# A Haar transform of the second image pair moved from GpSimd to TensorE as products with plus and minus the identity

**Profile.** How to read it: one execution, slowest core, us unless ns; L and a number is a source line. 1 busy time by engine, 2 the same in 40 slices (tenths; PEclk the granted TensorE clock), 3 DMA queues, 4 the chain that set the end, 5 groups by cost and what they waited for, 6 DMA issues and landing times.

```text
span 149.8 us, 2610 instructions; the slowest of 8 cores (147.5 to 149.8 us)
## 1 busy us (share of the span) xinstructions
PE 113.9 (76%) x882; PEld 81.3 (54%) x882; DVE 114.1 (76%) x298; ACT 66.3 (44%) x142; POOL 50.9 (34%) x67
## 2 busy tenths in 40 slices
PE   0000101999897698979999898998989899999991
PEld 0000101767685376656776576555656666667880
DVE  1389789858799699799676779958997751486793
ACT  3002050001632302275878758647565797722360
POOL 2337928982980605022603600000233071112000
PEclk9999999999999959999999999999999999999999
DMA  4989300600174788684375465106000000000007
GB/s 120 237 256 344 134 2 0 125 15 0 34 220 105 207 195 233 191 217 121 94 180 156 139 178 154 61 19 193 2 4 2 0 9 0 0 0 0 7 11 269
DMA packets 13394, 15.86 MB, mean 106 GB/s; under 512 B 2116, under 2 KB 10436, under 8 KB 13252
## 3 DMA queue, kind: packets, MB, share of 16 engines
q1 hardware_dynamic: 13284, 15.67, 37.3%
q10 hardware_dynamic: 96, 0.02, 0.1%
HBM read 10.34 MB, written 4.19 MB: 97 GB/s over the span
## 4 chain that ended last, share of the span: by engine, by line
PE 53%; DVE 18%; DMA 7%; POOL 7%; issue 5%; ACT 4%; SPq 3%; DVEq 0%; ACTq 0%; POOLq 0%
PE ps_o L1063 9%; PE ps_s L1048 7%; PE ps_m L1031 7%; DVE prob L674 5%; DVE negm L826 4%; PE ps_b L1003 4%; PE ps_a L996 4%; PE ps_m L1165 4%; DMA img<-x 4%; SPq L378 3%; PE ps_a L989 3%; PE ps_b L996 2%; DMA parts_scratch<-parts 2%; DMA ks<-parts_scratch 2%; ACT parts L521 2%
## 5 line engine op out<-in xcount | busy, mean ns | idle before, releaser
L826 DVE TENSOR_REDUCE negm<-ps_m 128x2 f32<-128x512 f32 x64 | 41.3, 682 | 11.1 <-PE ps_m L1031 10.9
L592 ACT ACTIVATE prob<-ps_s 128x512 f32<-128x512 f32 x56 | 32.2, 599 | 16.6 <-PE ps_s L1048 16.1
L1031 PE MATMUL ps_m<-ks,qs 96*128 96x256 bf16 x128 | 24.8, 279 | 2.0 <-DMA ks<-parts_scratch 1.9
L1048 PE MATMUL ps_s<-qs,ks 98*128 98x256 bf16 x112 | 21.3, 274 | 0.6 <-ACT prob L592 0.4
L1087 PE MATMUL ps_s<-w_attn,ident 128*128 128x256 f32 x42 | 13.3, 471 | 8.4 <-DVE img L322 8.4
L1063 PE MATMUL ps_o<-prob,vaug 128*32 128x256 f32 x256 | 17.1, 385 | 0.1
L464 POOL TENSOR_TENSOR parts<-res,parts 128x512 bf16<-128x512 f32 x7 | 8.4, 1200 | 22.0 <-ACT parts L521 22.0
L1031 PEld LDWEIGHTS ps_m<-ks,qs 96*128 96x128 bf16 x128 | 12.1, 99 | 5.8 <-DMA ks<-parts_scratch 2.6
L1087 PEld LDWEIGHTS ps_s<-w_attn,ident 128*128 128x128 f32 x42 | 9.6, 238 | 10.1 <-issue 8.5
L1048 PEld LDWEIGHTS ps_s<-qs,ks 98*128 98x128 bf16 x112 | 9.4, 98 | 8.2 <-ACT prob L592 4.7
L484 POOL TENSOR_SCALAR rs<-mv 128x2 f32<-128x2 f32 x4 | 0.8, 192 | 38.5 <-DVE mv L863 38.5
(11 more groups left out here) (153 smaller groups left out, 220.9 us busy)
## 6 DMA issues: line engine op xcount, KB each, us to landing
parts_scratch<-parts SPq DMA_DIRECT2D x8, 256.0 KB, 2.8
qs<-parts_scratch SPq DMA_DIRECT2D x16, 128.0 KB, 2.6
ks<-parts_scratch SPq DMA_DIRECT2D x16, 128.0 KB, 2.6
gw<-gate_w SPq DMA_DIRECT2D x1, 1152.0 KB, 10.0
img<-x SPq DMA_DIRECT2D x2, 512.0 KB, 8.3
h<-img SPq DMA_DIRECT2D x8, 128.0 KB, 2.8
parts_scratch<-parts SPq DMA_DIRECT2D x8, 128.0 KB, 2.4
ks<-parts_scratch SPq DMA_DIRECT2D x16, 64.0 KB, 2.6
```

What stands on the lines that cost most here:

```text
L592: act.activation(flat(prob[:, h % 8]), score_bank(i, h)[:], ACT.Exp, scale=SCALE).then_inc(exp_ok, 1)
L826: dve.tensor_reduce(negm[:, i % 2, half, c, 2 * j:2 * j + 2], scores, AX.X, ALU.max, negate=True).then_inc(max_ok, 1)
L1031: last = pe.matmul(ps_m[g % 3][:, j * T:(j + 1) * T], qs[i % 2][0:KS, 2 * pair + j, c * P:(c + 1) * P], ks[i % 2][0:KS, 2 * pair + j], sta ...
L1048: last = pe.matmul(score_bank(i, h)[:, c * T:(c + 1) * T], ks[i % 2][0:KM, h, c * P:(c + 1) * P], qs[i % 2][0:KM, h], start=True, stop=True)
```

**Old kernel.**

| | before |
|---|---|
| time, median of 3 runs | 152.38 us (151.85 to 153.23) |
| the profiled execution's own time | 151.6 us |
| its span (slowest of 8 cores) | 149.8 us |
| TensorE (PE) busy | 113.9 us, 76% |
| VectorE (DVE) busy | 114.1 us, 76% |
| ScalarE (ACT) busy | 66.3 us, 44% |
| GpSimd (POOL) busy | 50.9 us, 34% |
| TensorE idle before line 1087 (dummy products), released by `img` of line 322 | 8.4 us |
| chain that ended last: share of PE, DVE, POOL | 53%, 18%, 7% |

**Task.**

```python
# x: (32, 256, 256); per image
for _ in range(3):                       # Haar analysis, INV_SQRT2 per step and axis
    cur, h, v, d = dwt2(cur)             # a = even+odd over both axes; h, v, d the differences
    details.append((h, v, d))
rec = cur * sigmoid(cur.flat @ Wa + ba)
for (h, v, d), (Wd, bd) in zip(reversed(details), params):
    w = softmax(stack(h, v, d).flat @ Wd + bd)        # one weight for each band and image
    rec = idwt2(rec, h * w[0], v * w[1], d * w[2])    # Haar synthesis
h = rec                                               # 256 tokens x 256
h = h + attn(layernorm(h))    # 16 heads, K also serves as V, out @ Wo + bo
h = h + ffn(layernorm(h))     # activations quantised by their largest size, ternary weight
```

**Modification.** VectorE does the first pair's transform whole, all its gate products too. GpSimd makes a matrix `minus` (the negated identity) and does nothing else of the transforms until the second pair's gates scale its bands. For the second pair, levels 0 and 1 of the forward transform are sums of four strided views of the image in PSUM, each multiplied by `ident` or `minus` on TensorE (16 matmuls of 256 columns for level 0, 16 of 64 columns for level 1); ScalarE copies them to `coef`, and VectorE does level 2. TensorE runs 12 dummy products of 128 columns ahead of the first gate sum. On VectorE the first image's normalisation stands ahead of the second pair's small products, and the second pair's gate values ahead of the second image's normalisation; on TensorE the second gate sum stands inside the first image's projection.

```diff
-            pool.wait_ge(x_in[0], 16)
-            forward(pool, seq, 0, 0, POOL_PAIRS).then_inc(fwd0_pool, 1)
...
-            pool.tensor_tensor(junk[:, 2 * size:3 * size], coef[0][0][:, 1:4].rearrange("p b r c -> p (b r c)"),
-                               gw[:, 2 * size:3 * size], ALU.mult).then_inc(prod0_pool, 1)
-            pool.wait_ge(x_in[1], 16)
-            forward(pool, seq, 1, 0).then_inc(fwd_done, 1)
-            pool.wait_ge(scaled, LEVELS - 1)
-            pool.wait_ge(back1_ok, 1)
-            back_rows(pool, seq, 0, 0, POOL_PAIRS)
-            back_columns(pool, 0, 0, POOL_PAIRS).then_inc(rec_pool, 1)
-            pool.wait_ge(fwd_done, 1)
-            seq.link(forward(pool, seq, 1, 1))
-            forward(pool, seq, 1, 2).then_inc(fwd_done, 1)
+            pool.tensor_scalar(minus[:], ident[:], -1.0, None, ALU.mult).then_inc(made_pool, 1)
             pool.memset(vaug[:, :, :, :, D:2 * D], 1.0).then_inc(ones_ok, 1)
...
+            def forward_out(l):
+                for n, bands in enumerate(FORWARD_BANDS[l]):
+                    act.wait_ge(fwd1_ps, fwd1_count(l, n))
+                    r, c = BAND[l]
+                    to = coef[1][l][:, bands].rearrange("p b r c -> p (b r c)")
+                    copy(to, forward_banks(l)[n][:, 0:to.shape[1]]).then_inc(fwd1_ok, 1)
...
                 if t.s == FIRST_SLOT:
-                    gate_sum()
                     gate_exp(0)
                     gate_scale(0)
+                    for l in range(len(FORWARD_BANDS)):
+                        forward_out(l)
...
             def start():
                 dve.wait_ge(x_in[0], 16)
-                forward(dve, seq, 0, 0, DVE_PAIRS).then_inc(fwd0_dve, 1)
-                dve.wait_ge(fwd0_dve, 1)
-                dve.wait_ge(fwd0_pool, 1)
+                link(forward(dve, seq, 0, 0))
...
-                for n in (0, 1):
-                    gate_product(0, n, last=(n == 1))
+                for n in (0, 1, 2):
+                    gate_product(0, n, last=(n == 2))
...
-                back_rows(dve, seq, 0, 0, DVE_PAIRS)
-                back_columns(dve, 0, 0, DVE_PAIRS).then_inc(rec_ok, 1)
-                dve.wait_ge(fwd_done, 1)
+                back_rows(dve, seq, 0, 0)
+                back_columns(dve, 0, 0).then_inc(rec_ok, 1)
+                dve.wait_ge(fwd1_ok, fwd1_count(0, 1))
                 dve.wait_ge(gprod, 1)
                 for n in (0, 1, 2):
                     gate_product(1, n)
                 variance1(0)
-                dve.wait_ge(fwd_done, 2)
+                dve.wait_ge(fwd1_ok, fwd1_count(1, 0))
+                link(forward(dve, seq, 1, 2))
+                normalised1(0)
                 for n in (9, 6, 7, 8, 3, 4, 5):
                     gate_product(1, n, last=(n == 5))
-                normalised1(0)
                 weight_size()
                 gate_logits(1)
                 variance1(1)
-                gate_values(1)
-                normalised1(1)
...
                     if h == 5 and t.s == FIRST_SLOT + 1:
+                        gate_values(1)
                         low_part(0, 0)
+                        normalised1(1)
...
+            def forward_in(l):
+                r, c = BAND[l]
+                cur = img[1][:] if l == 0 else coef[1][l - 1][:, 0].rearrange("p r c -> p (r c)")
+                cur = cur.rearrange("p (r i c j) -> p i j r c", i=2, c=c, j=2)
+                for n, bands in enumerate(FORWARD_BANDS[l]):
+                    for b in range(bands.stop - bands.start):
+                        by_column, by_row = divmod(bands.start + b, 2)
+                        to = forward_banks(l)[n][:, b * r * c:(b + 1) * r * c].rearrange("p (r c) -> p r c", c=c)
+                        for i in range(2):
+                            for j in range(2):
+                                sign = minus if (by_column * j + by_row * i) % 2 else ident
+                                last = pe.matmul(to, sign[:], cur[:, i, j], start=(i + j == 0), stop=(i + j == 2))
+                    last.then_inc(fwd1_ps, 1)
...
                 if t.s == FIRST_SLOT:
+                    pe.wait_ge(gates_in, 16)
+                    warm_up(WARM_TO_GATES)
                     gate_sums(0)
+                    pe.wait_ge(x_in[1], 16)
+                    forward_in(0)
+                    pe.wait_ge(fwd1_ok, fwd1_count(0, 0))
+                    forward_in(1)
                     pe.wait_ge(attn_w_in, 16)
+                    pe.wait_ge(fwd1_ok, fwd1_count(0, 1))
                     pe.wait_ge(rec_ok, 1)
                     wake(WARM)
-                    gate_sums(1)
-                    wake(WARM_TO_IMAGE)
...
+                    if i == 1:
+                        wake(3)
                     pe.wait_ge(xn_ok, i + 1)
                     transposes(ps_a, xn[:, i % 2]).then_inc(xnT_ps, 1)
...
+                if h == t.f0 and i == 0:
+                    gate_sums(1)
```

More of the change, by code:

```diff
@@ L38 @@
 BAND = [(RB >> (l + 1), CW >> (l + 1)) for l in range(LEVELS)]
-DVE_PAIRS, POOL_PAIRS = (0, 3), (3, BAND[0][0])
 GATES = 3 * LEVELS + 1
+FORWARD_BANDS = [[slice(0, 2), slice(2, 4)], [slice(0, 4)]]
+WARM_TO_GATES = 12
 GW_SIZE = [9 * r * c for r, c in BAND] + [BAND[-1][0] * BAND[-1][1]]
@@ L65 @@
 LAST_SCORES = [[0], [1], [2, 3], [4, 5]] + [[h + 2] for h in range(4, H - 2)] + [[], []]
-WARM_TO_IMAGE = 5
 WARM_TO_KEYS = 5
@@ L134, in build @@
         ident = sb("ident", [P, P])
+        minus = sb("minus", [P, P])
         identb = sb("identb", [P, P], BF16)
@@ L169, in build @@
         pool_seq = sem("pool_seq")
[L171 to L175, removed]
+        fwd1_ps = sem("fwd1_ps")
+        fwd1_ok = sem("fwd1_ok")
         gprod = sem("gprod")
-        back1_ok = sem("back1_ok")
-        rec_pool = sem("rec_pool")
         glog_ps = sem("glog_ps")
@@ L303, in haar_views, with forward_banks, fwd1_count @@
                     coef[g][l][:, :, lo:hi])
+        def forward_banks(l):
+            return (ps_s, [ps_m[0]])[l]
+        def fwd1_count(l, n):
+            return sum(len(FORWARD_BANDS[k]) for k in range(l)) + n + 1
         def forward(eng, seq, g, l, pairs=None):
@@ L349, in tokens_in @@
                 sp.wait_ge(rec_ok, g + 1)
-                if g == 0:
-                    sp.wait_ge(rec_pool, 1)
                 for i in range(GI):
@@ L743, in start @@
                 back_rows(dve, seq, 0, 1)
-                back_columns(dve, 0, 1).then_inc(back1_ok, 1)
-                dve.wait_ge(back1_ok, 1)
+                link(back_columns(dve, 0, 1))
                 bands_scaled(0, 0)
-                back_rows(dve, seq, 0, 0, DVE_PAIRS)
-                back_columns(dve, 0, 0, DVE_PAIRS).then_inc(rec_ok, 1)
-                dve.wait_ge(fwd_done, 1)
+                back_rows(dve, seq, 0, 0)
+                back_columns(dve, 0, 0).then_inc(rec_ok, 1)
+                dve.wait_ge(fwd1_ok, fwd1_count(0, 1))
                 dve.wait_ge(gprod, 1)
@@ L1078, in gate_sums @@
                 pe.wait_ge(gprod, g + 1)
-                if g == 0:
-                    pe.wait_ge(gsum0_act, 1)
                 if g >= 1:
@@ L1083, in gate_sums, with warm_up @@
                 pe.matmul(ps_o[:, T:T + GATES], blk1[:], gpart[:, g], start=True, stop=True).then_inc(glog_ps, 1)
+            def forward_in(l):
[11 more added lines that the diff above has]
+                    last.then_inc(fwd1_ps, 1)
+            def warm_up(n):
+                for _ in range(n):
+                    pe.matmul(ps_s[0][:, 0:P], ident[:], ident[:], start=True, stop=True)
             def wake(n):
@@ L1246, in _ @@
             pe.wait_ge(made_dve, 2 + GI)
-            pe.wait_ge(made_pool, 3)
+            pe.wait_ge(made_pool, 4)
             run(slot)
```

**After the run.** The kernel now needs 1.5% less time.

| | before | after |
|---|---|---|
| time, median | 152.27 us (4 runs) | 149.87 us (4 runs) |
| ratio, 95% interval | | 0.9847 [0.9808, 0.9887] |
| GpSimd busy | 50.9 us | 34.2 us |
| TensorE busy | 113.9 us | 128.2 us |

The change saves 2.4 us. All ratios here compare fast executions alone, and the profiled one of the changed kernel, at 152.04 us, is a slow one (the three others took 149.4 to 149.94 us), so its ramp and its single cores are read here, and not its span of 149.9 us.

A forecast was written before the change was run, and what follows sets the result against it. The order of work on VectorE and GpSimd was taken to set the ramp's time: 4 us earlier at the first image's xn, about 2.5 us at the first scores, 2.2 us at the end, giving 150.2 us, range 148.0 to 152.6.

The forecast's parts named there:

- The first pair's end, 2 us earlier: GpSimd ended the first image pair's transform at 25.77 us; with VectorE doing it whole, the end was put at about 23.7 us.
- stalls of 2 and 1 us taken away: VectorE's waits beside GpSimd: some 2 us before the products end, 1 us in the small operations and handover behind them.
- 0.6 and 1.1 us of work added: VectorE's extra first-pair work: about 0.6 us for four longer operations, less one handover, and 1.1 us for a third 768-wide product.
- The first image's normalised tokens (xn), 4 us earlier: In the ramp: stores land near 27.3 us, variance ends 28.4, rstd on free GpSimd 29.5, xn 30.2 instead of 34.15.
- TensorE's 16 matmuls of level 0, at 0.48 us or 0.90 us each: Second pair's transform on TensorE: 7.7 to 14.4 us from about 15.4 us, ending at 23.1 us at the later pace.
- the rival that I had named: Slow TensorE ends level 0 at 29.8 us, xn 2 us later than before, 154.2 us; slower by over 1%: 0.13.
- The second image's normalised tokens, about 1.6 us earlier: Image 1 and the second pair gain less: gate sum inside image 0's projection, gate values ahead of xn.
- What reaches the first scores, 2.5 us: After the ramp, the DMA queue's order passes on about 2.5 us of the gain to the first scores.
- The new order: Second pair's gates on VectorE and TensorE: undoing it was to lose about 1 us, xn waiting for 1.4 us of products.
- the stretch from the first score products to the end: Of about 2.5 us gained at the first scores, 2.2 us were expected at the end.

**Why the prediction was right, and which of its terms were off.**

I forecast 150.2 us, 2.2 us less, from VectorE being free of GpSimd; 149.87 us were measured, 2.4 us less. The main cause is that GpSimd's second-pair transform no longer runs beside VectorE's first pair: with that transform alone put back on GpSimd the first pair's store came out 2.9 us later, and the kernel took 0.9957 [0.9919, 0.9996] of the time before instead of 0.9847 [0.9808, 0.9887]. Taking the first pair's last quarter from GpSimd too is the smaller part at the store, 1.3 us. With the first pair alone shared again the kernel took 1.0009 [0.9972, 1.0046] of the time before, but TensorE's clock fell on its slowest cores; with the clock held by dummy products it took 0.987 [0.9776, 0.9964], against 0.9818 [0.9776, 0.986] for the changed kernel with the same dummies, so what sharing costs the end by itself is not shown.

- *The first pair's end, 2 us earlier.* Mis-sized: 3.4 us on the mean of the cores (store's issue at 25.25, then 21.81 us). The forecast's own terms, stalls of 2 and 1 us taken away and 0.6 and 1.1 us of work added, come to 1.3 us and not to 2. On core 1, the products from the first 768-wide one to the last went from 4.64 us (11.75 to 16.39) to 2.73 us (11.63 to 14.36), the third product on VectorE included; the logits and gates from 3.82 to 2.65 us; the transform back from 5.56 to 5.12 us. A product without GpSimd beside it took 0.95 us, not the 1.1 us that I had put down, and the forward transform's longer rows cost nothing there, as VectorE then waited 0.72 us for level 0's gate weights.
- *The first image's normalised tokens (xn), 4 us earlier.* 4.2 us (32.80 to 28.56), but the sum was another one, so that the size is in part luck. Forecast were 2 us from the first pair's end and 2 us from GpSimd being free to make the rstd. Measured were 3.4 us from the first pair's end and 1.7 us from the rstd (3.17 to 1.47 us from the variance's last step to xn), and 0.9 us were lost between the store's issue and that step of the variance (4.38 to 5.28 us).
- *TensorE's 16 matmuls of level 0, at 0.48 us or 0.90 us each.* On the slowest core of the profile they took 7.3 us from 14.66 us, all at full clock, which is the shorter price. On 5 of 8 cores the clock read about half at their start, for over 3 us. That was a mild form of the rival that I had named, a slow transform that holds up the second pair's products on VectorE and with them the first image's variance. It accounts for the 0.9 us lost: from the store's issue to the variance's first step the five cores took 4.8 to 5.1 us, the three others 3.6 to 3.9, and with the clock held the mean was 3.6 us. The 2 us beyond the time before that the rival had forecast at xn did not come.
- *The second image's normalised tokens, about 1.6 us earlier.* 1.2 us (36.95 to 35.78). The new order costs here: with the order of before and the engines as changed they came at 33.23 us.
- *What reaches the first scores, 2.5 us.* 3.2 us did on the mean; then 2.5 us at the first exponential. On core 6 the first store of the first image's parts (split keys and queries) came 4.9 us earlier and the second 3.5: the 1.4 us between them went to ScalarE, whose copy of the second image's late tokens stands ahead of the parts, and the queue, in order, passed that on to the loads. Not foreseen: TensorE's wait for the second image's keys grew from 0.91 to 1.65 us on core 6, and on some cores its clock fell after 52 us; the two where it fell first had their first exponential at 61.76 and 62.09 us, the six others at 59.38 us on the mean. With dummy products that held the clock on all cores the kernel took 149.31 us, ratio 0.9818 [0.9776, 0.986], which overlaps the changed kernel's, so how much of the gain the falls took stays open.
- *The new order* was taken to carry about 1 us of the gain, as the first image's xn no longer waits for the second pair's small products. It did put that xn 0.5 us earlier than the order of before would (28.56 against 29.08 us), but carried nothing of the end: with the order of before and the engines as changed the kernel took 149.40 us, ratio 0.9809 [0.9743, 0.9875], as its first score products came earlier than those of the changed kernel (44.70 against 45.53 us).

The sum of 2.2 us thus came out near the measured 2.4 us although the ramp gave more than forecast (3.4 us at the first pair's end, not 2) and the stretch from the first score products to the end took 0.8 us back (3.2 to 2.4), not 0.3: the mechanism held, and the closeness of the number is in part two misses that cancelled.

**What to carry to other kernels.**

Where VectorE and GpSimd work side by side in SBUF, cost VectorE's short operations on two tensors by the length of GpSimd's sums beside them: a 0.17 us operation took 0.92 us here, while a reduction of one tensor kept its 0.16 us. Follow a gain in the ramp through the queue and its first wait, since 4.2 us at the first image were 2.5 us at the first exponential. And on eight cores look at the clock of each: after a wait of 2.23 us for keys one core's TensorE ran at half clock from 62 to 68 us, and an ablation can be misread for such falls, as the one with the first pair shared again was (1.0009 of the time before without dummies, 0.987 with the clock held).

**What the runs showed of the hardware that was not expected.**

GpSimd's memset of 2048 elements beside VectorE's 512-wide sums left them at 0.69 us, while its two-input sums of 512 elements stretched VectorE's operations of 3 and 9 elements to 1.88 us for three (0.49 us undisturbed) and 0.92 us for one (0.17 us), and left a reduction of 9 elements at 0.16 us. TensorE's clock falls did not strike all cores alike: with the same program 5 of 8 cores of one execution had half clock at the transform's start and 3 did not, and the waits ahead of it did not decide it alone: core 7 kept full clock after 1.94 us of idling ahead of the first gate sum, core 2 fell after 1.48 us. And a slow pace did not always show in the granted clock: on core 1 the 7 dummy matmuls ahead of the first image took 6.31 us in the kernel before, after 8.39 us of idling, and 3.24 us in the changed kernel, straight behind the transform, and the clock read 1.00 in both.
